# Audio tower on one core: the experts' weight split moved ahead of half 1's query shift, the scales moved into half 1's maxima pass

**Profiler page.** How to read it: one execution, slowest core, us unless ns; L and a number is a source line. 1 busy time by engine, 2 the same in 40 slices (tenths; PEclk the granted TensorE clock), 3 DMA queues, 4 the chain that set the end, 5 groups by cost and what they waited for, 6 DMA issues and landing times.

```text
span 264.1 us, 6536 instructions
## 1 busy us (share of the span) xinstructions
PE 227.6 (86%) x2710; PEld 175.2 (66%) x2710; DVE 182.2 (69%) x397; ACT 158.9 (60%) x271; POOL 67.6 (26%) x86
## 2 busy tenths in 40 slices
PE   7986997899889998965898897568899979999993
PEld 7763686688666686724557696444677957687883
DVE  3354564335982258489537679968789999999994
ACT  1437833351035856034487258369898988999880
POOL 7013025100003302994230400007004043042500
PEclk9999998699999999955999999557999999999999
DMA  8860000000000000000000000000000000000001
GB/s 185 305 231 0 2 2 2 4 4 2 2 0 4 2 2 2 2 0 0 1 2 0 2 0 2 0 1 1 0 2 0 2 17 5 15 20 20 21 18 37
DMA packets 8781, 6.10 MB, mean 23 GB/s; under 512 B 8112, under 2 KB 8112, under 8 KB 8624
## 3 DMA queue, kind: packets, MB, share of 16 engines
q1 hardware_dynamic: 8320, 3.83, 5.3%
q10 hardware_dynamic: 432, 1.85, 2.1%
HBM read 4.76 MB, written 0.92 MB: 22 GB/s over the span
## 4 chain that ended last, share of the span: by engine, by line
PE 60%; DVE 21%; ACT 12%; issue 4%; DMA 2%; SPq 0%; DVEq 0%; ACTq 0%
PE psum L1843 7%; PE psum L1566 7%; PE psum L1546 4%; PE psum L1498 3%; DVE arena L1182 3%; PE psum L1831 3%; PE psum L1845 3%; PE psum L1568 2%; PE psum L1832 2%; PE psum L1424 2%; DVE arena L1013 2%; PE psum L1622 2%; DMA arena<-x_dram 2%; PE psum L1713 2%; ACT arena L474 2%
## 5 line engine op out<-in xcount | busy, mean ns | idle before, releaser
L598 ACT ACTIVATE early<-psum,pk_att,scale 128x450 f32<-128x450 f32 x64 | 42.2, 735 | 4.9 <-PE psum L1832 4.7
L1182 DVE SCALAR_TENSOR_TENSOR arena<-early,scale,arena 128x900 f16<-128x900 f32 x32 | 37.6, 1206 | 1.1 <-ACT arena L587 0.7
L400 POOL TENSOR_SCALAR arena<-early,scale 128x900 f16<-128x900 f32 x6 | 17.8, 2971 | 45.3 <-ACT early L598 42.6
L1843 PE MATMUL psum<-pk_dft,arena 128*113 128x128 f16 x256 | 29.4, 243 | 0.0
L1845 PE MATMUL psum<-pk_dft,arena 128*113 128x64 f16 x256 | 29.0, 193 | 0.0
L1843 PEld LDWEIGHTS psum<-pk_dft,arena 128*113 128x113 f16 x256 | 28.4, 131 | 0.9
L1845 PEld LDWEIGHTS psum<-pk_dft,arena 128*113 128x113 f16 x256 | 28.2, 133 | 0.4
L835 DVE TENSOR_REDUCE mbuf<-psum 128x4 f32<-128x520 f32 x32 | 20.9, 693 | 9.4 <-PE psum L1498 9.4
L474 ACT ACTIVATE arena<-psum 128x1040 f32<-128x1040 f32 x16 | 16.6, 1037 | 16.1 <-PE psum L1546 16.0
L1831 PE MATMUL psum<-arena,amp 128*128 128x450 f16 x64 | 23.4, 366 | 1.1 <-ACT arena L579 0.9
L1832 PE MATMUL psum<-arena,amp 128*128 128x450 f16 x64 | 23.3, 364 | 0.0
(11 more groups left out here) (272 smaller groups left out, 518.0 us busy)
## 6 DMA issues: line engine op xcount, KB each, us to landing
pk_enc<-pack_enc_dram SPq DMA_DIRECT2D x1, 1125.5 KB, 7.9
arena<-x_dram SPq DMA_DIRECT2D x4, 256.0 KB, 4.7
out_dram<-arena SPq DMA_DIRECT2D x16, 56.0 KB
pk_ffn<-pack_ffn_dram ACTq DMA_DIRECT2D x1, 768.0 KB, 5.6
pk_att<-pack_att_dram ACTq DMA_DIRECT2D x1, 722.0 KB, 4.1
pk_qkv<-pack_qkv_dram SPq DMA_DIRECT2D x1, 690.0 KB, 6.1
pk_dft<-pack_dft_dram ACTq DMA_DIRECT2D x1, 320.0 KB, 3.4
out_dram<-arena SPq DMA_DIRECT2D x8, 0.5 KB
```

Source lines behind the costliest of these rows:

```text
L400: nc.gpsimd.tensor_scalar(hparts[:, t % 2, 0, 2:4, :], hid[:, t % 2, 2:4, :], s_hid, None, ALU.mult).then_inc(S["hi_pool"], 1)
L598: nc.scalar.activation(hid[:, t % 2, e, :], bank[up_bank(t, e)][:, 0:2 * LOUT], ACT.Gelu, bias=col["eb1"][:, e:e + 1], scale=inv_up).then_ ...
L1182: nc.vector.scalar_tensor_tensor(hparts[:, t % 2, 1, two, :], hid[:, t % 2, two, :], s_hid, hparts[:, t % 2, 0, two, :], ALU.mult, ALU.sub ...
L1843: mm(o, hparts[:, t % 2, 0, e, a:a + CH], down2[:, e, :, :].rearrange("p k d -> p (k d)"), start=e == 0 and (bb, ch) == (0, 0), stop=False)
```

**Timings so far.**

| | before |
|---|---|
| time, median of 2 (range) | 270.97 us (269.7 to 272.25) |
| profiled execution, its own time | 266.07 us |
| its span | 264.1 us |
| TensorE busy | 227.6 us (86%) |
| VectorE busy | 182.2 us (69%) |
| ScalarE busy | 158.9 us (60%) |
| GpSimd busy | 67.6 us (26%) |

**Computes.**

```python
amp = jnp.abs(jnp.fft.rfft(x, axis=1))
src = concat([x[:, -1:, :], amp], 1) + pos_encoding
src = layer_norm(src + mha(src, l_in_w, l_in_b, l_out_w, l_out_b))   # 8 heads of 8
src = layer_norm(src + relu(src @ ff_w1.T + ff_b1) @ ff_w2.T + ff_b2)
tau = clip(softplus(mha(src, ...)[:, -1:, :]) / 10, 0.01, 1.0)
h = windowed_sum(x, tau ** [31..0], normalised)                     # (16, 225, 64)
h = h + linear_attention(layernorm(h))
mask = one_hot(top_k(layernorm(h) @ Wg + bg, 2)).sum(-2)
g = gelu(einsum('td,edh->teh', layernorm(h), W1) + b1)
h = h + einsum('ted,te->td', einsum('teh,ehd->ted', g, W2) + b2, mask)
```

**Patch.** GpSimd keeps shift(0), then does the reduction over partitions, waits for the scales, does the whole split, and only then shift(1). VectorE writes the scales between score_max(19) and score_max(20), that is after the fourth of half 1's sixteen maxima, and no longer between tau_keys(0) and divide(6).

```diff
@@ GpSimd
             shift(0)
-            shift(1)
 
             pool.wait_ge(S["wmax_ready"], 1)
             nc.gpsimd.partition_all_reduce(wmax[:, 1, :], wmax[:, 0, :], P, RMAX).then_inc(S["wred_ready"], 1)
...
             nc.gpsimd.tensor_tensor(b2r[:, :], b2s[:, 0, :], b2s[:, 2, :], ALU.add).then_inc(S["wsplit_ready"], 1)
+
+            shift(1)
 
             pool.wait_ge(S["wsplit_ready"], 1)
             pool.wait_ge(S["bc_ready"], 1)
@@ VectorE
             score_max(18)
             divide(3)
             score_max(19)
+            weight_scales()
             score_max(20)
             attention_out(0)
             attention_out(1)
...
             tau_query(0)
             divide(5)
             tau_keys(0)
-            weight_scales()
             divide(6)
             tau_max(0)
             tau_normalise(0)
```

**After the run.** Change in run time: +2.8%.

| | before | after |
|---|---|---|
| time, median (range) | 272.09 us (267.25 to 274.45, 10 runs) | 277.08 us (274.66 to 278.86, 11 runs) |
| profiled execution, its own time | 266.07 us | 275.54 us |
| its span | 264.1 us | 273.4 us |
| its mean granted clock | 0.927 | 0.887 |
| TensorE, VectorE, GpSimd busy | 227.6, 182.2, 67.6 us | 235.6, 180.4, 66.0 us |

The change made the kernel slower: all eleven times after lie above all ten before, and the median of all runs rose by 4.99 us (1.8%). The ratios with an interval in this document leave out executions more than 1.5% above the fastest of the same kernel, which are most of those of the kernel before; here that ratio is 1.028, with a 95% interval of 1.021 to 1.035. So whether the loss is over 2% depends on which executions are compared and stays unclear.

The account below looks back on a forecast made before the run. The prediction took VectorE as full in the maxima pass, where it and TensorE hand each other two score buffers. It summed 270.97 + 3.5 (loss) - 1.8 (decay chain) = 272.7 us, between 269.2 and 276.6.

Parts of the forecast that it names:

- hardly any slack: Maxima pass of half 1: about 0.3 us of slack, so scales of 3.45 us bring the row maxima 3.2 us later.
- GpSimd's split would end at 89.4 us: GpSimd ahead of shift(1): the split starts at about 70.9 us and takes 18.5 us, as before.
- make the shift late by 0.3 us: Behind the split: first shift ready near 90.1 us, TensorE asking at 89.8, adding 0.3 to a loss of 3.5 us.
- the old place of the scales: VectorE, before the next reciprocal, which still waited 0.20 us for TensorE: removing the scales gives back 0 to 0.2 us.
- the decay chain: VectorE's decay chain with GpSimd quiet: 1.8 us back, 1.1 of it from the 128x4 instruction.
- its neighbours: Slowed VectorE instructions beside the 128x4 one in the decay chain: an estimated 0.7 us back.
- the sum: Whole kernel: 270.97 us plus 3.5 of loss minus 1.8 given back, 272.7 us.
- The way to the other side: Maxima pass: split stretches 3 us, stalls lower TensorE's clock, nothing given back; about 277.5 us; slower by over 2%, chance 0.12.

**Why the prediction was wrong.**

The change made the kernel slower, from 272.09 to 277.08 us in the medians (4.99 us, 1.8%). Forecast were 272.7 us, between 269.2 and 276.6, that is 1.7 us more than the 270.97 us of two runs.

The main cause is where the scales were put. Eighteen small linked instructions, 3.45 us on VectorE, now stand between two maxima of the pass over half 1, where TensorE writes scores into two buffers in turn and goes on only when VectorE has read one. TensorE waited 2.81 us in one piece, and the stretch at half clock in the pass grew from 13.7 to 20.5 us. Together this made the pass 4.77 us longer than in a profile of the kernel before that was near its median time (30.11 against 25.34 us). With the scales written before the pass began, in an idle time of VectorE, and everything else of the change kept, the kernel took 269.96 us and the pass 25.17; with half of them in the pass 274.1 and 27.91 us; with all 277.08 and 30.11 us. With GpSimd's split put back behind the shift and the scales left in the pass, the kernel took 277.54 us and the pass again 30.11. So GpSimd's new order cost nothing that these runs show.

Point by point:

- That the pass has hardly any slack and the scales push it back by about 3.2 us was right. With the wait of TensorE filled by matmuls that nobody reads, the half-clock stretch was 13.7 us, as long as in that profile of the kernel before (the second, of 271.86 us), and the pass was still 28.60 us long against 25.34: 3.26 us.
- That GpSimd's split would end at 89.4 us came true (89.27), but by luck: it began 1.5 us later than forecast (72.44, not 70.9) and took 16.83 us instead of the 18.5 of before. That it would then make the shift late by 0.3 us was wrong: the row maxima came only at 93.8 us, and GpSimd waited 4.99 us for them.
- That the old place of the scales had cost next to nothing was right: the reciprocal behind it now waits 3.57 us for TensorE instead of 0.20, and starts 20.77 us behind the row maxima, before the change as after it.
- That the decay chain (the small VectorE instructions that turn the output of the first block into the decays) would get 1.8 us back was right to 0.15 us: from the row maxima to the end of the chain it takes 36.19 us instead of 37.84, 1.65 us less. In it the instruction of 1.26 us (1.46 in the second profile) has shrunk to 0.16. That leaves 0.35 to 0.55 us for its neighbours, put at 0.7 by estimate.
- The step that failed is TensorE's clock, which the sum put at nothing: it took the durations of one profile as those of the kernel, and let the wait cost its own length only. That profile, of an execution of 266.07 us at a mean granted clock of 0.927, shows the maxima pass at full clock. The second profile of the same kernel, 271.86 us at 0.898, shows TensorE at half clock for 13.7 us of it, and eleven of thirteen other executions had a mean clock of 0.885 to 0.902. Against this second profile the change makes the pass 4.77 us longer, not 3.2: 3.3 of waiting, and 1.5 because the clock falls about 3 us sooner (71.4 us instead of 74.7) and the stretch at half clock grows from 13.7 to 20.5 us. The 1.5 is the difference to the kernel with the wait filled (30.11 against 28.60 us), which has the same wait for VectorE and 13.7 us at half clock. Each of these stretches is read from one profile of its kernel; with the same stall and the split behind the shift it was again 20.5 us, with half of the scales in the pass 17.1 us.

By this second profile of the kernel before and the one after, 4.77 for the pass, less 1.65 for the decay chain, make 3.12 us. With 0.37 by which the pass began later (taken as a difference between executions: in the two profiles of the unchanged kernel its start lies at 62.22 and 63.34 us, and at 63.71 after) it is 3.49 us at the end of the decay chain, and 3.5 us in span (273.4 to 269.9). The medians differ by 4.99 us. The 1.5 us between are not placed by any trace: the profile after is of one of the faster executions of its kernel (275.54 us at a mean clock of 0.887, median 277.08). They go with more half clock: the two runs of 277.04 and 277.08 us had a mean of 0.880, which is an estimated 4 us more at half clock than in the profile (twice the missing share of the clock times the span, 66 against 62 us). In the kernel with half the scales in the pass, a late stretch of some 3.5 us at half clock went with 1.5 us of span.

So the forecast was 4.4 us short of the median: 1.1 because the median before is 272.09 and not 270.97 us, 1.4 in pass and decay chain together, 0.4 in the start of the pass and 1.5 that no trace places.

The way to the other side that was named, 277.5 us, met the time in good part by luck. It was 270.97 + 3.5 and 3 us for a stretched split, with nothing given back in the decay chain; TensorE's lower clock was named in it but had no price of its own. TensorE's stall did cost clock, but the split did not stretch (16.83 us against 18.5) and the decay chain did give its time back.

VectorE's timeline of the second profile of the kernel before, and then GpSimd's, show what the decay chain got rid of:

```profile
119.12 1.46 DVE L1010 SCALAR_TENSOR_TENSOR tau_abs<-tau_t 128x4 f32<-128x4 f32 x1
```

```profile
118.45 2.12 POOL L360 TENSOR_TENSOR amp<-pk_ffn,amp 64x1024 f16<-64x1024 f32 x1
```

The 128x4 instruction has both of its inputs in SBUF (tau_t, taken twice); it begins while GpSimd's subtraction runs, and both end within 0.01 us of each other (120.58 and 120.57). In the Trainium skill, "SBUF — State Buffer", section "Who interferes with whom", a VectorE instruction with two SBUF inputs contends with a GpSimd instruction that reads SBUF, by an exclusive lock in which the order of issue decides who is blocked. The trace agrees: GpSimd's instruction began first, and VectorE's took 1.46 us here and 1.26 in the first profile, against 0.16 once the split was gone.

**What to carry to other kernels.**

- Small work on an engine is free only where that engine waits. The same 3.45 us cost nothing measurable in an idle time of VectorE just ahead of the pass; moved into the ping-pong of two score buffers they made that pass 4.9 us longer and the median 7.1 us higher; look in the timeline for an instruction with a wait in front of it (the bracket) before choosing the line.
- Before a sum is built on one profile, compare its mean granted clock and its own time with those of all runs. Here the profile (0.927, 266.07 us) stood 5 to 6 us below the median; a second profile, close to the median, had a stretch at half clock that the first did not have.
- Where some executions show TensorE at half clock in a stretch, price a stall there with a second term: here 3.3 us of waiting brought another 1.5 us of slower matmuls in the pass.

**What was not expected of the hardware.**

- The same kernel, unchanged, ran the maxima pass at full clock in one profile and 13.7 us of it at half clock in another, though TensorE was busy 4.10 and 4.19 of the 5 us from 65 to 70 in the two. The pass took 20.95 us in the one and 25.34 us in the other, 4.4 us more.
- Filling TensorE's wait of 2.81 us with ten unused matmul instructions (2.46 us) moved the fall of the clock back by about 4 us and shortened the stretch at half clock from 20.5 to 13.7 us, but did not take the fall away.
- With the split behind the shift and the scales in the pass, a 128x128 multiplication of VectorE (both inputs from SBUF) that took 0.29 us in the second profile of the kernel before took 2.12 us, beside GpSimd's subtraction from 107.81 to 109.94 us. The way from the row maxima to the end of the decay chain was 37.15 us, and 36.19 with the split out of the way. A contention that is taken out of one instruction can come back in another.

```profile
107.97 2.12 DVE L968 TENSOR_TENSOR q2m<-tau_q,pk_enc 128x128 f32<-128x128 f32 x1
```
